# A graph layer of 49 chunks of edges: six of the 758 row gathers replaced by 672 single-row copies on two other queues

## What was changed

The last two tiles of chunks 46, 47 and 48 (six tiles; the very last holds 32 edges, so 5 * 128 + 32 = 672 rows) are no longer gathered by GpSimd. In each of the 42 steps of the loop (chunks 3 to 44) the sync queue and ScalarE's queue each read eight node numbers from SBUF into registers and issue eight DMAs that copy one table row each, from HBM to HBM, into a new tensor `late`. ScalarE does so at the start of its step, the sync engine at the end of its step. At the start of the sync engine's steps 45, 46 and 47 two plain DMAs bring the rows of the next chunk's two tiles from `late` to `rows`, and VectorE waits for them as well.

```diff
+EACH = 16
...
+    last_tile = -(-edges // P) - (chunks - 1) * TILES - 1
+    late_tiles = {chunks - 3: range(TILES - 2, TILES), chunks - 2: range(TILES - 2, TILES),
+                  chunks - 1: range(last_tile - 1, last_tile + 1)}
+    late_from, late_to = BUFS, BUFS * ((chunks - 1) // BUFS - 1)
+    late_rows = late_from * EACH
+    late_home = {}
+    for late_c, some in late_tiles.items():
+        for t in some:
+            held = min(P, edges - (late_c * TILES + t) * P)
+            late_home[late_c, t] = (late_rows, held)
+            late_rows += held
+    assert late_rows <= late_to * EACH
+    late = nc.dram_tensor("late", (late_to * EACH, NROW), F32, kind="Internal").ap()
...
+        late_ids = normal[:, :, :, :].rearrange("p b t f -> p (b t f)").bitcast(I32)[0:1, 0:late_to * EACH]
...
+        def own_gathers(c):
+
+            return late_tiles[c][0] if isinstance(c, int) and c in late_tiles else gathers(c)
...
+        def fetch_late(eng, c, k0, k1, signal):
+
+            _, from_rows = nc.values_load_multi_w_load_instructions(
+                late_ids[0:1, bass.ds(c * EACH + k0, k1 - k0)], engines=[eng.engine], min_val=0, max_val=nodes - 1,
+                skip_runtime_bounds_check_because="source nodes of the edges, as the gathers use them unchecked")
+            for k in range(k0, k1):
+                eng.dma_start(late[bass.ds(c * EACH + k, 1), :], table[bass.ds(from_rows[k - k0], 1), :]
+                              ).then_inc(signal, 16)
...
+            sp.wait_ge(S["n_turned"], len(quads_all))
+            for (c, t), (first, held) in late_home.items():
+                at = (c * TILES + t) * P
+                sp.dma_start(late_ids[0:1, first:first + held], src_line[0:1, at:at + held]).then_inc(S["late_ids_in"], 16)
...
+            def load_late(c):
+
+                sp.wait_ge(S["late_out"], 8 * EACH * (late_to - late_from))
+                sp.wait_ge(S["late_out_a"], 8 * EACH * (late_to - late_from))
+                sp.wait_ge(S["msg_ready"], 2 * (c - BUFS) + 2)
+                wait(sp, S["late_in"], 16 * late_count(c))
+                for t in late_tiles[c]:
+                    first, held = late_home[c, t]
+                    sp.dma_start(rows[0:held, c % BUFS, t, :], late[first:first + held, :]).then_inc(S["late_in"], 16)
+
             def step(c, i, q):
 
                 if isinstance(c, int) and c == 0:
                     return
+                if isinstance(c, int) and c + 1 in late_tiles:
+                    load_late(c + 1)
...
                 store_windows(c - 2)
+                if not isinstance(c, int):
+                    fetch_late(sp, c, 0, EACH // 2, S["late_out"])
...
-                for t in range(raw_tiles(c), gathers(c)):
+                for t in range(raw_tiles(c), own_gathers(c)):
...
             def step(c, i, q):
                 after = ahead(c, i, q, 1)
+                if not isinstance(c, int):
+                    fetch_late(act, c, EACH // 2, EACH, S["late_out_a"])
                 if after:
                     turned_copy(*after, 0)
                     turned_copy(*after, 1)
...
+            act.wait_ge(S["late_ids_in"], 16 * len(late_home))
             over(act, chunks, BUFS, step)
...
+                if isinstance(d, int) and d in late_tiles:
+                    v.wait_ge(S["late_in"], 16 * late_count(d + 1))
```

More of the change, by code:

```diff
@@ L50, with gnn_program @@
 RAW = 24
-def gnn_program(nc, x, src_t, dst_t, dst_runs, half_marks, tile_marks, dst_line, edge, w_src, w_dst, w_edge,
+EACH = 16
+def gnn_program(nc, x, src_t, src_line, dst_t, dst_runs, half_marks, tile_marks, dst_line, edge, w_src, w_dst, w_edge,
                 a_src, a_dst, a_edge, out, nodes, edges):
@@ L224, in gnn_program @@
             weights_ready rescale_ready diag_ready factors_ready wt_ready msg_ready
-            agg_done agg_out carried final_link half_result result_ready windows_out part_link part_ready quarter_ready
+            agg_done agg_out carried final_link half_result result_ready windows_out part_link part_ready late_ids_in late_out late_out_a late_in quarter_ready
             any_fill any_in any_ids any_fetched any_turned any_z any_zt any_spread any_logits any_below any_exps
@@ L337, in raw_tiles, with late_count @@
             return max(0, min(TILES, RAW - c * TILES)) if isinstance(c, int) else 0
+        def late_count(c):
+            return sum(len(some) for d, some in late_tiles.items() if d < c)
         def fetched(c, i, q):
-            return 16 * (TILES * i + gathers(c) - raw_tiles(q))
+            spared = sum(TILES - own_gathers(d) for d in late_tiles if d < c and d % BUFS == q) if isinstance(c, int) else 0
+            return 16 * (TILES * i - spared + own_gathers(c) - raw_tiles(q))
+        def fetch_late(eng, c, k0, k1, signal):
[5 more added lines that the diff above has]
+                              ).then_inc(signal, 16)
         block = ctx.enter_context(nc.Block())
@@ L462, in step @@
                 if isinstance(c, int) and c == 2:
+                    sp.wait_ge(S["late_ids_in"], 16 * len(late_home))
                     sp.wait_ge(S["base_out"], 16 * (len(fills) + 1))
@@ L1399 @@
     arrays = {
-        "x": x, "src_t": np.ascontiguousarray(src.reshape(-1, P).T), "dst_t": np.ascontiguousarray(here.reshape(-1, P).T),
+        "x": x, "src_t": np.ascontiguousarray(src.reshape(-1, P).T), "src_line": src[None, :],
+        "dst_t": np.ascontiguousarray(here.reshape(-1, P).T),
         "dst_runs": runs.reshape(chunks, P, 3 * P), "half_marks": np.ascontiguousarray(half_marks),
```

## The computation

```python
h = jnp.maximum(_layernorm(x, axis=-1), 0.0)
...
h_src = (X @ W_src.T).reshape(n, H, D)
h_dst = (X @ W_dst.T).reshape(n, H, D)
e_src = jnp.einsum('nhd,hd->nh', h_src, attn_src)
e_dst = jnp.einsum('nhd,hd->nh', h_dst, attn_dst)
e = _leaky_relu(e_src[src] + e_dst[dst])
a = _edge_softmax(e, dst, n)
m = a[:, :, None] * h_src[src]
h_neigh = jax.ops.segment_sum(m, dst, num_segments=n)
h_edge = (X_edge @ W_edge.T).reshape(-1, H, D)
e_edge = jnp.einsum('ehd,hd->eh', h_edge, attn_edge)
e2 = _leaky_relu(e_edge + e_dst[dst])
a2 = _edge_softmax(e2, dst, n)
h_edge_agg = jax.ops.segment_sum(a2[:, :, None] * h_edge, dst, num_segments=n)
...
x = x + (h_dst + h_neigh + h_edge_agg)
```

## Where the time went without the edit

| what | before |
|---|---|
| time, median of 3 (lowest to highest) | 1017.58 us (1015.97 to 1017.61) |
| the profiled execution: its time / its span | 1016.27 us / 1014.4 us |
| busy: PE, DVE, POOL, ACT | 88%, 79%, 74%, 34% |
| L560, gathers: number, busy, idle before them | 758, 717.7 us, 232.0 us |
| L1168, first VectorE work of a chunk: idle until gathered rows / until `he` | 87.8 us in 30 / 19.5 us in 17 |
| ScalarE idle until TensorE's turn (L853) | 343.7 us in 95 |
| chain that ended last: POOL, issue, PE, DVE | 50%, 19%, 16%, 9% |

### One profiled run, no edit

How to read it: one execution, slowest core, us unless ns; L and a number is a source line. 1 busy time by engine, 2 the same in 40 slices (tenths; PEclk the granted TensorE clock), 3 DMA queues, 4 the chain that set the end, 5 groups by cost and what they waited for, 6 DMA issues and landing times.

```text
span 1014.4 us, 21888 instructions
## 1 busy us (share of the span) xinstructions
PE 894.2 (88%) x5608; PEld 748.5 (74%) x5608; DVE 796.4 (79%) x2177; ACT 347.5 (34%) x793; POOL 747.4 (74%) x797
## 2 busy tenths in 40 slices
PE   5889899999999988888998899889898988898897
PEld 4787777787877777766776777677677867776686
DVE  7787788888888777867787777777677867777886
ACT  6942233343323323322342333233322322332231
POOL 6777777777777777777777777777777777777770
PEclk9999999999999999999999999999989999999999
DMA  9769454454544444543454454345444544444430
GB/s 260 235 187 323 140 160 133 122 170 117 168 122 135 154 118 125 165 117 115 133 157 116 117 155 135 115 120 161 126 115 127 164 117 117 141 149 115 119 77 20
DMA packets 116188, 143.67 MB, mean 142 GB/s; under 512 B 39872, under 2 KB 97104, under 8 KB 109888
## 3 DMA queue, kind: packets, MB, share of 16 engines
q1 hardware_dynamic: 90704, 88.99, 27.6%
q0 software_dynamic: 25024, 54.35, 20.8%
q10 hardware_dynamic: 432, 0.00, 0.0%
HBM read 126.80 MB, written 16.46 MB: 141 GB/s over the span
## 4 chain that ended last, share of the span: by engine, by line
POOL 50%; issue 19%; PE 16%; DVE 9%; SPq 2%; DMA 1%; ACT 1%; POOLq 0%; DVEq 0%; ACTq 0%
POOL rows L560 48%; PE proj_ps L657 6%; PE agg_ps L708 6%; POOL rows L531 2%; PE turn_ps L645 1%; SPq L432 1%; SPq L431 1%; PE agg_ps L718 1%; DVE msg L1133 1%; DVE msg L1130 1%; DVE wt_ps L1214 1%; DVE run_max L1215 1%; PE agg_ps L628 1%; DVE wt_ps L1181 1%; DVE run_max L1182 1%
## 5 line engine op out<-in xcount | busy, mean ns | idle before, releaser
L560 POOL DMA_INDIRECT rows<-table,idx x758 | 717.7, 947 | 232.0 <-issue 229.8
L708 PE MATMUL agg_ps<-msg,hot_memory 128*128 128x264 f32 x1564 | 412.9, 404 | 0.6 <-DVE xn L1269 0.6
L708 PEld LDWEIGHTS agg_ps<-msg,hot_memory 128*128 128x128 f32 x1564 | 291.5, 199 | 43.7 <-DVE xn L1269 0.8
L657 PE MATMUL proj_ps<-w_edge_t,xe 128*128 128x132 f32 x1564 | 271.2, 310 | 0.2 <-ACT turned L853 0.2
L657 PEld LDWEIGHTS proj_ps<-w_edge_t,xe 128*128 128x128 f32 x1564 | 239.9, 191 | 12.8 <-ACT turned L853 0.5
L853 ACT ACTIVATE turned<-turn_ps 128x512 bf16<-128x512 f32 x196 | 116.7, 596 | 352.2 <-PE turn_ps L645 343.7
L865 ACT ACTIVATE he<-proj_ps 128x432 f32<-128x432 f32 (+1 forms) x293 | 138.6, 490 | 104.4 <-PE proj_ps L658 104.3
L658 PE MATMUL proj_ps<-window,turned 128*128 128x12 bf16 x782 | 133.7, 171 | 0.0
L645 PE MATMUL turn_ps<-ident,hot_memory 128*128 128x128 f32 x782 | 126.2, 285 | 0.0
L1041 DVE TENSOR_TENSOR hot_memory<-wt_ps,rel 128x1024 f32<-128x1024 f32 x98 | 118.9, 1215 | 0.1
L1133 DVE TENSOR_TENSOR msg<-he,wt_ps 128x1024 f32<-128x1024 f32 (+1 forms) x100 | 118.8, 1188 | 0.0
(11 more groups left out here) (137 smaller groups left out, 854.6 us busy)
## 6 DMA issues: line engine op xcount, KB each, us to landing
xe<-edge SPq DMA_DIRECT2D x49, 1024.0 KB
rows<-table,idx POOLq DMA_INDIRECT x758
runs<-dst_runs SPq DMA_DIRECT2D x49, 192.0 KB
base_rows<-base SPq DMA_DIRECT2D x98, 64.0 KB
out<-result SPq DMA_DIRECT2D x94, 64.0 KB
table<-hot_memory SPq DMA_DIRECT2D x12, 272.0 KB
base<-xn SPq DMA_DIRECT2D x3, 1024.0 KB, 10.6
out<-xn SPq DMA_DIRECT2D x3, 1024.0 KB
```

What stands on the lines that cost most here:

```text
L560: g_.indirect_dma_start(out=rows[0:held, q, t, :], out_offset=None, in_=table[:, :], in_offset=bass.IndirectOffsetOnAxis(ap=idx[0:held, id ...
L657: pe.matmul(proj_ps[n % 2][:, o:o + ROW], xe[:, q, t, :], w_edge_t[:, :], start=True, stop=True)
L708: pe.matmul(agg_ps[s][:, 0:G * GC], hot[:, q, t, :], msg[:, t, :, :].rearrange("p g k -> p (g k)"), start=(t == s * HALF), stop=False)
```

## Forecast, written ahead of the run

GpSimd's gathers were taken to set the pace through chunk 45 (934.3 us), VectorE and TensorE work the 80 us behind. Sum: 1017.6 + 0 for spared gathers + 1 for a later landing = about 1019 us, range 1015 to 1040.

## Timing with the edit

The edit cost 5.0% of the run time.

The changed kernel takes 1067.93 us (1064.49 to 1069.94, 4 runs) against 1016.8 us; the ratio is 1.0499 (95% interval 1.0465 to 1.0534), 51 us slower and outside the predicted range. The profiled execution took 1066.09 us, with a span of 1064.2 us.

The account below looks back on a forecast made before the run.

Parts of the forecast that it names:

- The spared gathers are worth 0: Chunks 46 to 48: rows complete 2.5, 5.0 and 7.5 us earlier, but never the last thing waited for; gain 0.
- ScalarE's eight issues just about fit in the 6.47 us in which it waits for TensorE: Loop steps, chunks 3 to 44: ScalarE issues its eight copies in its 6.47 us wait for TensorE's first turn; no added time.
- A small overrun is taken up by VectorE's wait for the gather: Loop steps, chunks 3 to 44: VectorE's 2.33 us of waiting for the gather absorbs a small overrun of ScalarE's copies.
- The slow rival: ScalarE's copies take 9.3 us, outlasting slack by 0.5 us in 42 steps: 21 us, 1039 us; slower by over 0.2%: 0.45.
- The sync queue has room, and its copies cost 1 us: Loop steps: eight copies take 5 to 7 us with register loads; later edge load lands chunk 45 1 us later.

## Looking back

### Why the prediction was wrong

Predicted: about 1019 us, with a range of 1015 to 1040. Measured: 1067.93 us.

**The main cause.** ScalarE's eight copies per step outlast its slack, the time in which nobody waits for it; its exponential comes late, TensorE waits about 2 us for what hangs on it, and in 30 of the 42 steps it then runs its next matmuls in part at the lower clock. With ScalarE's copies alone the kernel took 1062.77 us, 45.5 us over before; with five of them per step instead of eight it took 1016.92 us, no slower than before.

**The spared gathers are worth 0: right.** With the gathers spared and no copies made, the kernel took 1016.85 us (ratio 0.9998, 0.9987 to 1.0008). In the kernel before, VectorE's order check holds TensorE until 954.98 us, the last rows of chunk 46 land at about 954.3 us (the last gather starts at 951.74 and takes some 2.53 us to land), and the rows of 46 to 48 are never what is waited for.

**ScalarE's eight issues just about fit in the 6.47 us in which it waits for TensorE: wrong, in the price.** I took 0.54 us from the distance of two plain loads on the sync queue. A row copy with two addresses from registers takes 0.89 us from one to the next on ScalarE, of which 0.65 us are the issue itself; eight of them with the register load ahead hold ScalarE for 8.3 to 8.8 us.

**A small overrun is taken up by VectorE's wait for the gather: wrong, in the stretch it was read from.** I read the gap and the 2.33 us of waiting in one step at 510 us and took GpSimd to set the pace from the start. In chunks 3 to 14 it does not: the steps are 17.9 us, released by `he`, ScalarE's gap is 5.28 us (at 160.8 us), and VectorE waits for no gather. The profile page of before had the hint: 17 waits for `he` beside 30 for rows. Behind its gap ScalarE idles another 0.24 and 1.37 us there, 6.9 us in all; what goes beyond that lengthens the step, and no wait for a gather takes it up. In these 12 steps 33.8 of the 49.6 us were lost.

**The slow rival, 1039 us, had the right mechanism and missed its second half.** It put 0.5 us on each of 42 steps, by an overrun of 2.8 us less 2.33 of slack. The overrun was smaller, 1.2 to 1.8 us of VectorE waiting for ScalarE. But in most steps TensorE, having waited about 2 us, then ran eight matmuls in 3.18 us instead of 1.95 and two in 1.09 instead of 0.61; the granted clock of such a step was 0.92 instead of 1.00. The 12 steps at full clock took 19.3 us in the mean, the 30 others 21.1, and the mean of all, 20.6, lies above the gathers' 19.97. By an estimate from these rows, which no run tried, 42 steps of 19.3 us from 119.45 us on end at about 930 us, ahead of the 934.3 us at which chunk 45's rows land before: without the slower clock the gathers would then have hidden ScalarE's overrun.

**The sync queue has room, and its copies cost 1 us: wrong.** With the sync queue's copies alone the kernel took 1038.07 us, 21 us over before. Two things add up. The copies stand ahead of the load of node numbers for GpSimd, which then waits 8 us once, for chunk 6, and gathers that pace the later chunks never win that back; with six copies per step at the same place instead of eight it took 1021.18 us, and one wait of 5.4 us was left. And eight copies take 7.5 to 8.0 us of a queue that has other work, so that its own step becomes 20.33 us, above the gathers' 19.97; with the eight copies moved behind the loads the kernel still took 1034.33 us. Part of that length is not the copies themselves: where the loop turns, in each third step, the queue stood 3.1 to 3.7 us with eight copies against 0.83 us before. By an estimate from these rows, about 2.5 us less in each third step is 0.8 us per step, and 20.33 less 0.8 is 19.5 us, below the gathers' pace. With six copies both the copies and the stall were shorter, so which of the two was needed for the loss stays open. The prediction held 5 to 7 us against a room that it gave no figure for, and did not add up that queue's step. Before, the queue waited 433.3 us in 47 times for VectorE's results, 9.2 us a time; the copies, their register load (0.5 to 0.7 us) and the longer turn of the loop take about as much, and 23.2 us of waiting were left.

**How the two add.** 45.5 and 21 us alone, 51 us together: the steps are 20.5 us in the mean with ScalarE's copies alone, and the sync queue's own step is 20.33 us. This reads as two limits on the same step of which mostly the longer counts; that reading is argued and not tested. The traffic of the copies is not the main cause: 336 of them cost 45.5 us on ScalarE's queue and 21 us on the sync queue, and 210 on ScalarE's cost nothing. Not settled is what decides in a single step whether the clock falls.

### What to carry to other kernels

Work put on a queue that "has time" must fit into the slack of that queue in every stretch, the one in which compute catches up included: list the start of each step over the whole loop before taking a gap from one of them. Price an issue by the same kind of issue (addresses from registers, the same engine), and sum the queue's whole step against the pace. And a wait of TensorE costs more than its length when its clock falls after it: here 1.7 us more in such a step.

### What the runs showed that I had not expected

- A threshold instead of a slope: five copies per step on ScalarE cost nothing that the runs show (1016.92 us), eight cost 45.5 us.
- A longer loop body stalled its queue where the loop turns. With eight copies in each of three steps the sync queue stood 3.17 us there, against 0.48 us in another step, and the instruction queue moved 0.67 MB in 82 packets; with six it was 0.14 MB in 17, and the stall was 0.88 us (756.91 to 757.79), near the 0.83 us of before. With the eight copies on ScalarE alone it was 0.14 MB in 17 too, so the extra packets belong to the sync queue's code. The Trainium skill, "Runtime: NRT & Kernel Launch", section "Instruction fetch mechanics", says that a taken branch to code outside the engine's small instruction memory makes it fetch before it goes on; the packets and the stall here agree.
- Six copies per step on the sync queue leave gathers evenly issued but bunch the steps: 17.8 us (741.30 to 759.10), then 23.1 us (to 782.15).
